# The second batch's query, key and value projections as three fp32r products, with the second batch's first norm moved earlier

## The chip, the cores and the metric

The kernel runs on one NeuronCore of a Trainium2 chip. The metric is the time of one execution on the device in microseconds (us). The kernel before takes 509.13 us (median of 3 runs, 508.78 to 510.15). The engines are TensorE (PE in the profile, its weight loads PEld), VectorE (DVE), ScalarE (ACT), GpSimd (POOL) and SyncE (SP, whose queue issues DMAs).

## The reference

One transformer layer with conditioning, all in fp32: B = 2 batches, S = 1024 tokens, D = 256 features, 16 heads of 16 features, a feed-forward part of F = 1024.

```
xn = modulate(layernorm(x) * ln1_w + ln1_b, split(t_emb @ wt_attn + bt_attn))
q, k, v = xn @ wq + bq, xn @ wk + bk, xn @ wv + bv        # per head
attn = softmax(q @ k^T / sqrt(16));  x = x + (attn @ v) @ wo + bo
xn = modulate(layernorm(x) * ln2_w + ln2_b, split(t_emb @ wt_ffn + bt_ffn))
out = x + gelu(xn @ w1 + b1) @ w2 + b2
```

## The kernel before

Tokens lie in 16 tiles of 128; four tiles make a group `tg` of 512 tokens, so groups 0 and 1 are batch 0, groups 2 and 3 batch 1. Each engine has one instruction stream; engines wait for each other by semaphores that count.

The work is cut into pieces. `T` transposes the normalised input of one group and one half of the features (four fp32 transposes on TensorE) and ScalarE reads the result from PSUM, applies the modulation and writes `xn_t` (L846). `Q` and `K` of block `k` (128 features; blocks 0 and 1 are batch 0, 2 and 3 batch 1) and of half `tgl` of the tokens take two pieces, each one fp32 product of a 128x128 weight with 512 columns (L666). The profile counts an fp32 product as two matmuls. `V` of a group and a pair of tiles takes two pieces, each two fp32 products with 256 columns (L677). ScalarE reads all of these out of PSUM (L852, L856).

Scores must be accurate, so Q and K are split afterwards into a high part, rounded to fp32r, and a low part, the difference (`split`, L1002 on VectorE for block 0, L517 on GpSimd for the other blocks). DMAs gather the parts per pair of heads into `stack` (`load_head`, L404), and one fp32r product over 48 rows gives a score tile. The feed-forward part does its products as three fp32r products of high and low parts (`three_products`, L742).

The order is: a head (`head_work`, L185) that normalises batch 0 and projects it; then a loop of steps `s` from -13 to 127. `LEAD` is 13: in step `s` TensorE makes the four score tiles ("M", L752) of unit `s + 13`, of which VectorE takes the negated row maxima (L1032, `tile_max`), and from step -2 on the four transposed score tiles ("E", L764) of step `s + 2`, which ScalarE exponentiates into `probs` (L876), and from step 0 on the products with V ("PV", L780). A unit is 128 queries of one pair of heads against all keys, a pair has 8 units. The maxima of a pair are transposed ("turn", L684), stored by two DMAs of SP (L463) as one more row of `stack`, and wait at step 8p - 2 for the first "E" of pair p.

The steps -13 to -3 are called the ramp. They have no "E", and so the list `early` (L199) is put there, three pieces a step: the rest of block 1 and all of batch 1 (32 pieces). After the last step comes a tail with the rest of the layer.

At build time `plan()` (L288) walks through TensorE's order with a rough cost for each piece and gives each item the PSUM bank that is free first by that reckoning. It writes no order; it only names banks, and the order in which ScalarE and VectorE read follows TensorE's.

The norm of batch 1: VectorE takes `moments` and `variances` of groups 2 and 3 after it has split block 0; ScalarE takes both square roots (`deviation`) just ahead of reading ("Q", 1, 0); VectorE inverts both (`deviations`) after `modulation(1)`; GpSimd then normalises both groups (L421, eight tiles) and goes on to split block 1, once all loads of the first four pairs have landed.

Of the kernel before, what the change touches and what calls it, by code (L numbers as in the profile page):

```python
# [7 lines left out]
ACT = mybir.ActivationFunctionType  # L8
# [3 lines left out]
P = 128  # L12
# [10 lines left out]
def layer_program(nc, x, cond, ln1_w, ln1_b, ln2_w, ln2_b, wq, bq, wk, bk, wv, bv, wo, bo,  # L23
# [31 lines left out]
    with ExitStack() as ctx:  # L55
# [47 lines left out]
        with ExitStack() as first_use:  # L103
            def sb1(name, shape, dt):
# [23 lines left out]


        sums_sb = [w[:, :, :].rearrange("p c d -> p (c d)")[:, 0:2 * TB * VW].rearrange("p (t h w) -> p t h w", t=TB, h=2)  # L130
                   for w in (wq_sb, wk_sb)]
# [29 lines left out]
            sem("stats2_step"), sem("var2_ready"), sem("std2_ready"), sem("rstd2_ready"))  # L161
        minus_half_made = sem("minus_half_made")
        xhat2_ready = sem("xhat2_ready")
        hid_high_ready, hid_ready = sem("hid_high_ready"), sem("hid_ready")
# [123 lines left out]
        def plan():  # L288
# [27 lines left out]
            for s in range(-LEAD, STEPS):  # L316
                unit, step, seen = s + LEAD, s + AHEAD, 0
                banks = range(7) if s < 0 else range(8)
                for token in sequence(s):
# [6 lines left out]
                    elif token[0] == "Z":  # L326
                        clock["pe"] += 0.2 + 0.9 * token[1] / 512.0
                    elif token == "turn":
                        visit(turned_in[s] + (0,), 0.4, banks)
                    elif token == "W":  # L330
                        for piece in side_work[s]:
                            visit(piece, 0.9 if piece[0] in "QKVO" else 0.5, banks)
                    else:
                        kind, couple = token
                        if kind == "M":
                            visit(("M", unit) + divmod(couple, 2) + (0,), 0.13, banks)
                        else:
                            visit(("E", step, SCORE_ORDER[couple], 0), 0.13, banks)
                            seen += 1
# [160 lines left out]
        def _(pool):  # L500
# [111 lines left out]
        def _(pe):  # L612
# [30 lines left out]
            def side_piece(kind, *rest):  # L643
# [14 lines left out]
                elif kind in "QK":  # L658
                    _, k, tgl = item
                    b, c = divmod(k, DC)  # L660
                    tokens = slice(tgl * 512, (tgl + 1) * 512)
                    pe.wait_ge(*finished(("T", 2 * b + tgl, piece)))
                    if piece == 0:
                        pe.wait_ge(wqk_in, 32)
                    feats = slice(c * P, (c + 1) * P)
                    mm = nc.tensor.matmul(to, (wq_sb if kind == "Q" else wk_sb)[:, piece, feats],  # L666
                                          xn_t[:, piece, tokens], start=(piece == 0), stop=(piece == DC - 1))
                    if piece == DC - 1:
                        mm.then_inc(act_psum, 1)
                elif kind == "V":  # L670
                    _, tg, pr = item
                    token = ((4 * tg + 2 * pr + piece) % TB) * P
                    if piece == 0:
                        pe.wait_ge(*finished(("T", tg, DC - 1)))
                        pe.wait_ge(wv_in, 16)
                    for k in range(DC):
                        last = nc.tensor.matmul(to[:, piece * D:(piece + 1) * D], xn_t[:, k, token:token + P],  # L677
                                                wv_sb[:, k, :], start=(k == 0), stop=(k == DC - 1))
                    if piece == 1:
# [149 lines left out]
        def _(act):  # L829
# [10 lines left out]
            def read_bank(item):  # L840
# [3 lines left out]
                if kind == "T":  # L844
                    b, tokens = which // 2, slice((which % 2) * 512, (which % 2) * 512 + 512)
                    nc.scalar.activation(xn_t[:, part, tokens], src, ACT.Identity, bias=mod_add[:, 0, part, b:b + 1],  # L846
                                         scale=mod_mul[:, 0, part, b:b + 1]).then_inc(act_done, 1)
                elif kind in "QK":
# [40 lines left out]
            for item in closed_in(head_work, "scalar"):  # L889
                if item == ("T", 0, 1):  # L890
                    deviation(1)
                if item == ("Q", 0, 0):
                    act.wait_ge(cols_ready, 2)
                if item == ("V", 0, 0):
                    act.wait_ge(v_ones_made, 1)
                if item == ("V", 1, 0):

                    act.wait_ge(ones_made, 2)
                    act.wait_ge(full_split, 4)
                    load_head(act, 0, 1, HALVES[1])  # L900
                if item == ("Q", 1, 0):
                    deviation(2)
                    deviation(3)

# [45 lines left out]
        def _(dve):  # L950
# [74 lines left out]
            for tg in (2, 3):  # L1025
                deviations(tg)

# [127 lines left out]
```

## Time and profile before

| | |
|---|---|
| median of 3 runs | 509.13 us (508.78 to 510.15) |
| profiled execution | 510.7 us, span 508.7 us, TensorE clock 0.997 of full |
| TensorE busy | 500.3 us, 98% of the span |
| VectorE busy | 400.9 us, 79% |
| ScalarE busy | 339.2 us, 67% |
| GpSimd busy | 157.7 us, 31% |
| chain that ended last | TensorE 94%, L666 (Q and K) 6%, L677 (V) 3% |

The span goes from the first to the last instruction; the other 2.0 us of the profiled execution lie around it. Rows of a timeline give start and length in us, the engine, the line, the operation, and in brackets the idle time before it with what ended it. Matmuls overlap: the distance from one row's start to the next says what a piece costs, not its length.

### The profile page before, as it was taken

The numbers are of one execution on the slowest core, as the hardware profiler recorded it, in microseconds if no ns is written. First come the engines' busy times: TensorE is split into PE (matmuls) and PEld (weight loads), VectorE is DVE, ScalarE is ACT, GpSimd is POOL, SyncE is SP. The second block draws the span as 40 slices with busy tenths as digits, with TensorE's granted clock in tenths as the row PEclk, the third lists the DMA queues.
The fourth block names the chain that finished last, engine by engine and source line by source line (L and its number), as shares of the span: only waits on it lengthen the run. The fifth ranks groups of instructions, "written<-read, shape, count | busy, mean of one in ns | idle before, by whom it ended". The sixth has DMA issues, their size and how long they took to land.

```text
span 508.7 us, 9199 instructions
## 1 busy us (share of the span) xinstructions
PE 500.3 (98%) x3520; PEld 258.6 (51%) x3520; DVE 400.9 (79%) x741; ACT 339.2 (67%) x631; POOL 157.7 (31%) x148
## 2 busy tenths in 40 slices
PE   7999999999999999999999999999999999999997
PEld 4565453334333343334334444343334289898987
DVE  7367789999999999999999899999980067566271
ACT  1443348888888888888886768989898851413040
POOL 3033810112022571020824908921120701930000
PEclk9999999999999999999999999999999999999999
DMA  8269100325135053152253505050000000101011
GB/s 269 61 95 134 43 1 2 38 28 63 21 45 63 3 64 48 18 62 26 41 89 141 62 2 63 2 64 1 2 2 1 1 1 1 43 1 41 1 42 43
DMA packets 12559, 21.97 MB, mean 43 GB/s; under 512 B 2274, under 2 KB 8964, under 8 KB 12036
## 3 DMA queue, kind: packets, MB, share of 16 engines
q1 hardware_dynamic: 11564, 20.14, 23.8%
q10 hardware_dynamic: 952, 1.25, 0.9%
q8 instruction: 28, 0.46, 0.4%
q14 instruction: 15, 0.12, 0.1%
HBM read 6.57 MB, written 2.10 MB: 17 GB/s over the span
## 4 chain that ended last, share of the span: by engine, by line
PE 94%; DMA 2%; DVE 1%; SPq 1%; ACT 1%; issue 1%; ACTq 0%
PE psum L780 25%; PE psum L752 23%; PE psum L744 18%; PE psum L764 10%; PE psum L666 6%; PE psum L711 3%; PE psum L677 3%; PE psum L690 2%; DVE neg_half L1032 1%; DMA full<-in_L_cond_bv 1%; PE psum L617 1%; PE psum L655 1%; PE psum L700 1%; PE psum L719 1%; DMA stack<-neg_max_t 1%; PE psum L684 1%
## 5 line engine op out<-in xcount | busy, mean ns | idle before, releaser
L1032 DVE TENSOR_REDUCE neg_half<-psum 128x1 f32<-128x512 f32 x512 | 316.0, 679 | 19.2 <-PE psum L752 17.3
L876 ACT ACTIVATE probs<-psum 128x512 f32<-128x512 f32 x512 | 272.7, 600 | 47.4 <-PE psum L764 46.8
L764 PE MATMUL psum<-stack 49*128 49x512 f32 x512 | 182.5, 450 | 0.1
L752 PE MATMUL psum<-stack 48*128 48x512 f32 x512 | 176.8, 443 | 0.7 <-DMA stack<-neg_max_t 0.7
L780 PE MATMUL psum<-probs,v_sb 128*17 128x256 f32 (+1 forms) x1496 | 146.6, 464 | 0.2 <-ACT probs L876 0.2
L752 PEld LDWEIGHTS psum<-stack 48*128 48x128 f32 x512 | 77.9, 185 | 116.3 <-DVE neg_half L1032 58.0
L764 PEld LDWEIGHTS psum<-stack 49*128 49x128 f32 x512 | 80.1, 184 | 15.2 <-ACT probs L876 12.4
L546 POOL TENSOR_TENSOR rsum<-wq_sb,minus_one 128x16 f32<-128x16 f32 x8 | 23.3, 2910 | 115.7 <-ACT wq_sb L864 115.7
L884 ACT ACTIVATE hid_full<-psum,cols 128x512 f32<-128x512 f32 x32 | 21.7, 689 | 51.5 <-PE psum L744 51.5
L780 PEld LDWEIGHTS psum<-probs,v_sb 128*17 128x17 f32 x1496 | 24.8, 95 | 57.4 <-issue 29.1
L744 PE MATMUL psum<-w_high,stack 128*128 128x256 f32 x256 | 47.0, 283 | 0.0
L546 POOL TENSOR_TENSOR rsum<-wk_sb,minus_one 128x16 f32<-128x16 f32 x7 | 20.3, 2907 | 80.2 <-ACT wk_sb L864 80.2
L744 PE MATMUL psum<-xn_of,w_high 128*128 128x512 f32 x128 | 41.1, 402 | 0.0
L744 PEld LDWEIGHTS psum<-w_high,stack 128*128 128x128 f32 x256 | 40.2, 192 | 0.2
L744 PE MATMUL psum<-w_low,stack 128*128 128x256 f32 x128 | 36.2, 283 | 0.0
L1070 DVE TENSOR_TENSOR x_sb<-psum,x_sb 128x256 f32<-128x256 f32 x16 | 6.0, 425 | 30.0 <-PE psum L744 30.0
L744 PEld LDWEIGHTS psum<-xn_of,w_high 128*128 128x128 f32 x128 | 23.5, 188 | 5.4 <-issue 0.5
L1108 DVE TENSOR_TENSOR stack<-hid_full,stack 128x512 fp32r<-128x512 f32 x32 | 24.8, 775 | 1.1
L744 PE MATMUL psum<-xn_of,w_low 128*128 128x512 f32 x64 | 25.2, 394 | 0.0
L744 PEld LDWEIGHTS psum<-w_low,stack 128*128 128x128 f32 x128 | 24.5, 192 | 0.2
L1106 DVE CAST stack<-hid_full 128x512 fp32r<-128x512 f32 x32 | 15.7, 490 | 9.3 <-ACT hid_full L884 9.3
L1056 DVE RECIPROCAL rsum<-psum 128x16 f32<-128x16 f32 x1 | 0.3, 257 | 27.9 <-PE psum L690 27.9
(89 smaller groups left out, 400.4 us busy)
## 6 DMA issues: line engine op xcount, KB each, us to landing
stack<-parts SPq DMA_DIRECT2D x90, 128.0 KB, 4.4
w_sb<-in_L_cond_w SPq DMA_DIRECT2D x2, 1024.0 KB, 8.9
out_dram<-x_sb SPq DMA_DIRECT2D x8, 256.0 KB, 2.2
x_sb<-in_x SPq DMA_DIRECT2D x3, 512.0 KB, 6.9
stack<-parts SPq DMA_DIRECT2D x9, 64.0 KB, 2.5
x_sb<-in_x ACTq DMA_DIRECT2D x1, 512.0 KB, 3.4
attn<-in_L_cond_wt_attn ACTq DMA_DIRECT2D x1, 512.0 KB, 6.2
attn<-in_L_cond_wt_ffn SPq DMA_DIRECT2D x1, 512.0 KB, 8.1
```

The costliest lines, as they stand in the source:

```text
L546: nc.gpsimd.tensor_tensor(rs, sums_sb[p % 2][:, :, :, HD], minus_one[:, :, :], ALU.pow).then_inc(rsum_ready, 1)
L666: mm = nc.tensor.matmul(to, (wq_sb if kind == "Q" else wk_sb)[:, piece, feats], xn_t[:, piece, tokens], start=(piece == 0), stop=(piece == ...
L677: last = nc.tensor.matmul(to[:, piece * D:(piece + 1) * D], xn_t[:, k, token:token + P], wv_sb[:, k, :], start=(k == 0), stop=(k == DC - 1))
L744: mm = nc.tensor.matmul(to, w[a], act[b], start=first and i == 0, stop=last and i == 2)
L752: nc.tensor.matmul(psum[:, bank["M", unit, side, h], :], stack_side(p, h, KS, 0)[:, qc * P:(qc + 1) * P], stack_side(p, h, KS, 1)[:, side ...
L764: nc.tensor.matmul(psum[:, bank["E", step, j], :], stack_side(p, h, KS + 1, 1)[:, kc * P:(kc + 1) * P], queries[:, half, :, :], start=True ...
L780: last = nc.tensor.matmul(psum[32 * j:32 * j + VW, bank["S", p], queries], v_sb[:, b, kc, c * (H // DC) + head + j % 2, :], probs[:, step ...
L876: nc.scalar.activation(probs[:, step % PROBS, j, :], psum[:, bank["E", step, j], :], ACT.Exp, scale=SCALE).then_inc(act_done, 1)
L884: nc.scalar.activation(hid_full[:, n % 4, :], psum[:, bank["H", tg, f], :], ACT.Gelu, bias=cols[:, B1 + f:B1 + f + 1]).then_inc(hid_full_r ...
L1032: nc.vector.tensor_reduce(neg_half[:, p % 2, side, TB * h + qc:TB * h + qc + 1], psum[:, bank["M", unit, side, h], :], axis=AX_X, op=ALU.m ...
L1106: nc.vector.tensor_copy(hid_high[:, f, :], hid_full[:, n % 4, :]).then_inc(hid_high_ready, 1)
L1108: nc.vector.tensor_tensor(hid_low[:, f, :], hid_full[:, n % 4, :], hid_high[:, f, :], ALU.subtract).then_inc(hid_ready, 1)
```

## The change

Five things change; lines are those of the kernel before.

Q, K and V of batch 1 (24 of the 32 pieces of `early`) are made as three fp32r products each, of high and low parts of the weights (in `w1_high`, `w1_low`, not in use yet) and of `xn` (in `xn2_of_1`, not in use yet, over the memory of `probs`). A Q or K piece issues three fp32r matmuls with 512 columns in place of one fp32 product, a V piece six with 256 columns in place of two.

ScalarE writes each `T` of batch 1 twice, once into `xn_t` and once, rounded, into the high part. GpSimd gets the split of the three weights (three CASTs and three subtractions on 128x512) and four subtractions for the low parts of `xn`.

The norm of batch 1 goes into the head: VectorE takes moments and variances of group 2 ahead of the first two splits of block 0, and its reciprocal, then those of group 3, behind them; ScalarE takes the square roots ahead of V(0, 0) and V(0, 1). GpSimd's order is: normalise group 2, split Q's and K's weights, normalise group 3, split V's weights, low parts of groups 2 and 3, then as before.

The list `early` gets another order: both `T` of group 2 come first, and the first piece of block 2 comes in the third step with group 3's `T`.

`plan()` reckons 0.7 for batch 1's and for the head of the loop's Q, K, V pieces in place of 0.9.

```diff
+        xn_parts = xn2_of_1
+        w_parts = {side: [w[:, :, i * D:(i + 1) * D] for w in (w1_high, w1_low)] for i, side in enumerate("QKV")}
...
-        early = (pieces(("Q", 1, 1), ("T", 2, 0), ("T", 2, 1)) + projections(2, 0) +
-                 pieces(("V", 2, 0), ("V", 2, 1), ("K", 1, 1), ("T", 3, 0), ("T", 3, 1)) + projections(2, 1) +
-                 projections(3, 0) + projections(3, 1) + pieces(("V", 3, 0), ("V", 3, 1)))
+        early = (pieces(("T", 2, 0), ("T", 2, 1), ("Q", 1, 1), ("K", 1, 1), ("T", 3, 0), ("T", 3, 1)) +
+                 projections(2, 0) + projections(3, 0) + pieces(("V", 2, 0), ("V", 2, 1)) +
+                 projections(2, 1) + projections(3, 1) + pieces(("V", 3, 0), ("V", 3, 1)))
+        early_whole = pieces(("Q", 1, 1), ("K", 1, 1))
...
-                            visit(piece, 0.9 if piece[0] in "QKVO" else 0.5, banks)
+                            visit(piece, 0.9 if piece[0] == "O" or piece in early_whole else 0.7 if piece[0] in "QKV" else 0.5, banks)
...
+            def split_weights(side):
+                i, w = "QKV".index(side), {"Q": wq_sb, "K": wk_sb, "V": wv_sb}[side]
+                pool.wait_ge(*((wv_in, 16) if side == "V" else (wqk_in, 32)))
+                high, low = w_parts[side]
+                nc.gpsimd.tensor_copy(high, w[:, :, :]).then_inc(qkv_high, 1)
+                pool.wait_ge(qkv_high, i + 1)
+                nc.gpsimd.tensor_tensor(low, w[:, :, :], high, ALU.subtract).then_inc(qkv_split, 1)
...
+            def second_part(tg):
+                tokens = slice((tg % 2) * 512, (tg % 2) * 512 + 512)
+                for c in range(DC):
+                    pool.wait_ge(*finished(("T", tg, c)))
+                    nc.gpsimd.tensor_tensor(xn_parts[:, 1, c, tokens], xn_t[:, c, tokens],
+                                            xn_parts[:, 0, c, tokens], ALU.subtract).then_inc(xn_split, 1)
+            normalise(2)
+            split_weights("Q")
+            split_weights("K")
+            normalise(3)
+            split_weights("V")
+            second_part(2)
+            second_part(3)
...
+                        pe.wait_ge(xn_split, DC * tgl + piece + 1)
+                        if piece == 0:
+                            pe.wait_ge(qkv_split, 2)
+                        mm = three_products(to, [w[:, piece, feats] for w in w_parts[kind]],
+                                            [xn_parts[:, n, piece, tokens] for n in range(2)],
+                                            piece == 0, piece == DC - 1)
...
+                        if piece == 0:
+                            pe.wait_ge(xn_split, DC * (tg % 2) + DC)
+                            pe.wait_ge(qkv_split, 3)
+                        for k in range(DC):
+                            last = three_products(to[:, piece * D:(piece + 1) * D],
+                                                  [xn_parts[:, n, k, token:token + P] for n in range(2)],
+                                                  [w[:, k, :] for w in w_parts["V"]], k == 0, k == DC - 1)
...
+                    for to in [xn_t] + [xn_parts[:, 0]] * b:
+                        last = nc.scalar.activation(to[:, part, tokens], src, ACT.Identity, bias=mod_add[:, 0, part, b:b + 1],
+                                                    scale=mod_mul[:, 0, part, b:b + 1])
+                    last.then_inc(act_done, 1)
...
                 if item == ("V", 0, 0):
+                    deviation(2)
                     act.wait_ge(v_ones_made, 1)
+                if item == ("V", 0, 1):
+                    deviation(3)
...
                 if item == ("Q", 1, 0):
-                    deviation(2)
-                    deviation(3)
...
             normalise(1)
-            for item in block_items(0):
+            moments(2)
+            variances(2)
+            for item in block_items(0)[:2]:
                 split(item)
-            for tg in (2, 3):
-                moments(tg)
-                variances(tg)
+            deviations(2)
+            moments(3)
+            variances(3)
+            for item in block_items(0)[2:]:
+                split(item)
+            deviations(3)
             modulation(1)
-            for tg in (2, 3):
-                deviations(tg)
```

## Rows read from the trace of the kernel before

**Rows 1.** Windows: length; busy (count) of PE, PEld, DVE, ACT, POOL; clock, DMA, GB/s.
```profile
35.75:71.31 35.56, 35.45 (x136) 17.79 (x135) 27.37 (x46) 12.32 (x18) 20.34 (x25) 1.00 0.43 72
...
92.00:112.00 20.00, 20.00 (x175) 7.91 (x173) 19.77 (x35) 17.47 (x35) 3.56 (x2) 1.00 0.32 41
```

**Rows 2.** Waits, 34 to 72 and 72 to 420 us: total us, times, longest.
```profile
DVE neg_half L1032 <- PE psum L752: 10.6, 11, 3.0
...
DVE neg_half L1032 <- PE psum L752: 6.7, 21, 0.6
```

**Rows 3.** Timeline of VectorE in the ramp.
```profile
36.28 2.48 DVE L1032 TENSOR_REDUCE neg_half<-psum 128x1 f32<-128x512 f32 x4 [2.97 <-PE psum L752]
...
64.76 0.27 DVE L1049 CAST neg_max_t<-psum 16x128 fp32r<-16x128 f32 x1
...
69.25 7.18 DVE L1032 TENSOR_REDUCE neg_half<-psum 128x1 f32<-128x512 f32 x11 [0.96 <-PE psum L752]
```

**Rows 4.** Timeline of TensorE in the ramp.
```profile
35.75 0.73 PE L752 MATMUL psum<-stack 48*128 48x512 f32 x4
...
38.51 0.63 PE L655 MATMUL psum<-ident,attn 128*128 128x128 f32 x4
39.07 0.73 PE L752 MATMUL psum<-stack 48*128 48x512 f32 x4
...
40.22 1.02 PE L666 MATMUL psum<-xn_t,wq_sb 128*128 128x512 f32 x2
41.08 1.02 PE L666 MATMUL psum<-xn_t,wk_sb 128*128 128x512 f32 x2
...
61.83 0.73 PE L752 MATMUL psum<-stack 48*128 48x512 f32 x4
...
68.72 0.73 PE L752 MATMUL psum<-stack 48*128 48x512 f32 x4
...
71.31 0.50 PE L752 MATMUL psum<-stack 48*128 48x512 f32 x1
```

**Rows 5.** Timeline of TensorE in the tail: products of three.
```profile
421.06 0.63 PE L744 MATMUL psum<-xn_of,w_high 128*128 128x512 f32 x2
...
421.76 0.63 PE L744 MATMUL psum<-xn_of,w_high 128*128 128x512 f32 x2
...
424.12 0.40 PE L744 MATMUL psum<-w_high,stack 128*128 128x256 f32 x2
...
424.48 0.40 PE L744 MATMUL psum<-w_high,stack 128*128 128x256 f32 x2
```

**Rows 6.** Timelines of GpSimd and ScalarE.
```profile
33.52 9.65 POOL L421 TENSOR_SCALAR attn<-x_sb,mean_var,rstd 128x256 f32<-128x256 f32 x8 [28.00 <-DVE rstd L969]
52.66 0.61 POOL L521 CAST parts<-full 128x512 fp32r<-128x512 f32 x1 [9.48 <-DMA stack<-parts]
53.36 1.27 POOL L523 TENSOR_TENSOR parts<-full,parts 128x512 fp32r<-128x512 f32 x1
...
22.08 0.59 ACT L856 COPY v_sb<-psum 128x512 f32<-128x512 f32 x1 [0.63 <-PE psum L677]
...
39.17 0.78 ACT L846 ACTIVATE xn_t<-psum,mod_add,mod_mul 128x512 f32<-128x512 f32 x1
```

**Rows 7.** Timelines of GpSimd and VectorE where both work on SBUF.
```profile
439.72 1.49 POOL L523 TENSOR_TENSOR xn_of<-full,xn_of 128x512 fp32r<-128x512 f32 x1
...
440.09 1.67 DVE L1108 TENSOR_TENSOR stack<-hid_full,stack 128x512 fp32r<-128x512 f32 x1
```

**Rows 8.** VectorE's first and last split of block 0; DMA busy tenths, 20 to 36 us.
```profile
19.34 0.43 DVE L1006 CAST parts<-full 128x512 fp32r<-128x512 f32 x1 [4.07 <-ACT full L852]
...
26.84 0.69 DVE L1008 TENSOR_TENSOR parts<-full,parts 128x512 fp32r<-128x512 f32 x1
...
DMA  0000000375586595510000889984000079896999
```

**Rows 9.** The longest trip of a row of maxima, in the chain of waits.
```profile
168.66 3.69 DMA stack<-neg_max_t
```

More of the change, by code:

```diff
@@ L162, in layer_program @@
         minus_half_made = sem("minus_half_made")
+        qkv_high, qkv_split, xn_split = sem("qkv_high"), sem("qkv_split"), sem("xn_split")
         xhat2_ready = sem("xhat2_ready")
@@ L508, in _, with normalise @@
             pool.wait_ge(ones_made, 2)
+            def split_weights(side):
[5 more added lines that the diff above has]
+                nc.gpsimd.tensor_tensor(low, w[:, :, :], high, ALU.subtract).then_inc(qkv_split, 1)
             pool.wait_ge(xhat_ready, TB)
-            for tg in (2, 3):
+            def normalise(tg):
                 pool.wait_ge(rstd_ready, tg + 1)
@@ L661, in side_piece @@
                     tokens = slice(tgl * 512, (tgl + 1) * 512)
-                    pe.wait_ge(*finished(("T", 2 * b + tgl, piece)))
-                    if piece == 0:
-                        pe.wait_ge(wqk_in, 32)
                     feats = slice(c * P, (c + 1) * P)
-                    mm = nc.tensor.matmul(to, (wq_sb if kind == "Q" else wk_sb)[:, piece, feats],
-                                          xn_t[:, piece, tokens], start=(piece == 0), stop=(piece == DC - 1))
+                    if b == 0:
+                        pe.wait_ge(*finished(("T", 2 * b + tgl, piece)))
+                        if piece == 0:
+                            pe.wait_ge(wqk_in, 32)
+                        mm = nc.tensor.matmul(to, (wq_sb if kind == "Q" else wk_sb)[:, piece, feats],
+                                              xn_t[:, piece, tokens], start=(piece == 0), stop=(piece == DC - 1))
+                    else:
+                        pe.wait_ge(xn_split, DC * tgl + piece + 1)
[4 more added lines that the diff above has]
+                                            piece == 0, piece == DC - 1)
                     if piece == DC - 1:
@@ L672, in side_piece @@
                     token = ((4 * tg + 2 * pr + piece) % TB) * P
[L673 to L678, printed above, removed]
+                    if tg < TG // B:
+                        if piece == 0:
+                            pe.wait_ge(*finished(("T", tg, DC - 1)))
+                            pe.wait_ge(wv_in, 16)
+                        for k in range(DC):
+                            last = nc.tensor.matmul(to[:, piece * D:(piece + 1) * D], xn_t[:, k, token:token + P],
+                                                    wv_sb[:, k, :], start=(k == 0), stop=(k == DC - 1))
+                    else:
+                        if piece == 0:
+                            pe.wait_ge(xn_split, DC * (tg % 2) + DC)
+                            pe.wait_ge(qkv_split, 3)
+                        for k in range(DC):
+                            last = three_products(to[:, piece * D:(piece + 1) * D],
+                                                  [xn_parts[:, n, k, token:token + P] for n in range(2)],
+                                                  [w[:, k, :] for w in w_parts["V"]], k == 0, k == DC - 1)
                     if piece == 1:
@@ L1018, in _ @@
             normalise(1)
-            for item in block_items(0):
+            moments(2)
+            variances(2)
+            for item in block_items(0)[:2]:
                 split(item)
-            for tg in (2, 3):
-                moments(tg)
-                variances(tg)
+            deviations(2)
[4 more added lines that the diff above has]
+            deviations(3)
             modulation(1)
-            for tg in (2, 3):
-                deviations(tg)
             def tile_max(unit, side, h):
```

2 lines of the change are left out of this document (removed).

## The prediction

> **What bounds the kernel now.** I read the page's table first, then busy time by stretch, the waits of VectorE, the timelines of TensorE and VectorE in the ramp, and last those of GpSimd and ScalarE, which the change loads. The page alone says that TensorE is busy for 98% of the span, but a matmul's row in this trace is longer than its distance to the next, so that share hides who waits for whom. The stretches tell it better. In one pair of the loop VectorE works 19.77 of 20 us [rows 1]: there VectorE's four row maxima a step set the pace, and TensorE fits in. In the ramp it is the other way round: VectorE works only 27.37 of 35.56 us [rows 1]. Its waits for score tiles sum to 10.6 us in 11 times, of which 3.0 is before its first tile, so 7.6 us of idle time lie between its reductions; in all the rest of the kernel such waits are 6.7 us in 21 times [rows 2]. From 69.25 us on it has eleven reductions without a gap [rows 3]. So the reader is to see this: the ramp ends when TensorE has done its pieces, VectorE has 7.6 us of room in it, and whatever the ramp loses is passed on to a loop that VectorE paces and to a tail that TensorE fills. Nothing in loop or tail goes by an event outside this order: loads, maxima and divisions are all released by steps.
>
> **The change part by part.** The products first. The ramp's eleven steps run from 35.75 to 71.31, 35.56 us [rows 4]. An fp32 product with 512 columns costs the distance from 40.22 to 41.08, 0.86 us [rows 4]. Two steps with three such pieces take 68.72 - 61.83 = 6.89, so one takes 3.445, of which 3 x 0.86 are pieces and 0.865 the four score tiles with the switch between kinds. The last step of the ramp, with two V pieces, takes 71.31 - 68.72 = 2.59, less 0.865 that is 0.86 for a V piece. A three-product piece with 512 columns costs 421.76 - 421.06 = 0.70, and one with 256 columns 424.48 - 424.12 = 0.36 [rows 5], so a new V piece, with two of these, 0.72. These rows have the same shapes and kinds as the new pieces. Sixteen Q and K pieces give 16 x 0.16 = 2.56, eight V pieces 8 x 0.14 = 1.12, together 3.68 us. The pieces of block 1 stay as they are.
>
> The Trainium skill ("FP8 and Floating Point Precision", section "TensorE Precision Notes") says that true fp32 is four passes through the array. By that, three products would cost three quarters of an fp32 one, an estimate of 0.645 in place of 0.70, and the saving would be 5.2 us, not 3.7. The row of 0.70 decides for me, but the rule gets a place among the rivals.
>
> The order of pieces. Now the first T of group 2 waits for GpSimd: eight tiles from 33.52 in 9.65 us [rows 6] means four at 38.35, and the T starts at 38.51 [rows 4]. Without a wait the first step would take 0.865 + 2 x 0.86 + about 0.5 for a T (38.51 to 39.07 less a switch) = 3.1, and it takes 39.07 - 35.75 = 3.32. So 0.2 us go, since the norm will be done some 10 us earlier. Ramp: 35.56 - 3.68 - 0.2 = 31.68, and step -2 begins at 67.43, 3.9 us earlier.
>
> What VectorE makes of it. Its four maxima take 2.48 and begin 0.53 behind the step (69.25 against 68.72) [rows 3, 4]. New steps take 0.865 + 3 x 0.70 = 2.97 to 3.0, still longer than 2.48, so VectorE stays behind no more than before, until the last: step -3 is now 0.865 + 1.44 = 2.30, shorter than 2.48. It begins at 65.13, VectorE works from 65.66 to 68.14, and its unbroken run then starts 71.73 - 68.14 = 3.6 us earlier than now (71.73 is 69.25 + 2.48). That is the gain I take: 3.6 us, the 3.9 less what VectorE can't follow. Its idle time in the ramp should fall from 7.6 to 4.
>
> GpSimd. It gets three splits of weights and four subtractions: CAST 0.61 and subtraction 1.27 [rows 6], 3 x 1.9 + 4 x 1.27 = 10.8 us, and begins earlier. ScalarE reads V(0, 0) at 22.08 after 0.63 idle [rows 6], room for the square root of group 2, so the norm can start at about 22. Then 4.8 (group 2), 3.8 (Q, K), 4.8 (group 3), 1.9 (V) bring it to 37.3. T of group 3 is issued at 35.75 + 2.7 + 3.45 + 0.7 = 42.6 and needs group 3's norm, at 35.4. The first three-product piece, at some 43.5, needs the low part of T(2, 0): ScalarE, from the end of the T at some 37.1, writes it by 38.6 (two reads of 0.78) [rows 6], GpSimd subtracts until 39.9. That leaves 3.6 us of slack, the tightest of the new waits. Queued on TensorE behind it would be the ramp's score tiles and all that follow, so a delay beyond 3.6 us costs its full length. Group 3's parts come at about 47.5 and are needed in step -7, after 53. GpSimd's split of block 1 starts at 52.66 now, held 9.48 us by the loads of the first four pairs [rows 6]; the added work is over by 48, inside that wait. If the cover were gone, the split would still have until the loads of pair 4, behind step 7.
>
> ScalarE. Four more reads of 0.78, 3 us, in a stretch where it works 12.32 of 35.56 us [rows 1]: nothing, unless a PSUM bank is wanted meanwhile. No row shows a bank held for two reads. Bounds: 0, and 4 x 0.78 = 3.1 us if each were waited for in full. I take 0, because seven banks serve four score tiles and one or two pieces a step, and the two T of a step are followed by pieces that need one new bank; the other end goes to a rival. The two square roots in the head lie in ScalarE's idle time, and those ahead of Q(1, 0) vanish, also in idle time. No DMA is added.
>
> VectorE in the head: moments of group 2 move ahead of the first splits, into the gap of 4.07 us that ends at 19.34 [rows 8], those of group 3 into the next gap. The new thing is that GpSimd now works on SBUF while VectorE splits the second half of block 0. In the tail a VectorE subtraction that met one of GpSimd took 1.67 us against 0.69 [rows 7, 8], 0.98 more. The four operations of these two splits could each wait so: bounds 0 and 4 x 0.98 = 3.9 us; I take 2. Behind them hang the loads of the first pair's second half: the last split ends at 27.53 and the DMA engines fall idle at 31.2 (slice 28 of 0.4 us from 20) [rows 8], 3.7 us later. With 2 us more that is 33.2, with 3.9 it is 35.1; the first score tiles want them at 35.75 [rows 4]. So it costs nothing at either bound, but it uses up nearly all the slack at one. The later loads slide with it by 2 to 4 us; those of the second pair are wanted after 59.
>
> The Trainium skill ("SBUF — State Buffer", section "Who interferes with whom") speaks against the change here: a VectorE instruction with two SBUF inputs, or a copy in a two-port mode, and a GpSimd one lock each other out for a whole instruction. The trace agrees, with the 1.67 us above. By the rule each of the four waits for at most one GpSimd instruction, and its sum is no other than the upper bound.
>
> The maxima of pair 0. Step -5 will begin at 65.13 - 3.0 - 2.97 = 59.2; VectorE has turned them 3.20 behind that step (64.76 + 0.27 - 61.83) [rows 3, 4], at 62.4, and step -2 wants them at 67.4: 5.0 us. The longest trip seen is 3.69 behind its issue [rows 9], which leaves 1.3 us for the issue itself. Hidden.
>
> plan() names other banks. The same items end the ramp in the same order, so the loop should meet the same pattern with other names: 0.
>
> **Sum.** 3.6 us off the profiled execution: 510.7 - 3.6 = 507.1, its span 508.7 - 3.6 = 505.1. The profiled execution is 1.6 above the median of the runs, so the median becomes 509.13 - 3.6 = 505.5.
>
> **The rivals.** First, three products cost three quarters of an fp32 one, 0.645 a piece and 0.65 for V: 24 x 0.215 = 5.2, with the 0.2 of the wait and less 0.4 that VectorE can't follow, 5.0: 504.1. For it: weight loads beside other matmuls might hide better than in the tail. Against it: the 0.70 repeats without a gap. 0.10.
>
> Second, the ramp's steps are held by banks: T's second read, or a late tile of VectorE (the step leaves it only 0.5 us). At most 3.1 us are lost, half of it is 1.5: 507.0. For it: VectorE's tiles free their banks just before the next step wants them. 0.11.
>
> Third, no change: something other than VectorE paces the loop, so that the earlier start is taken back: 509.1. Against it: 19.77 of 20 us. 0.07.
>
> Fourth, on the other side: the banks as named now make VectorE wait in the loop. The place is the first score tile of a pair, where the sums of the pair hold one more bank; the price is the longest such wait seen in the loop, 0.6 us [rows 2], once in each of 16 pairs, 9.6 us: 509.13 - 3.6 + 9.6 = 515.1. It decides from 0.32 us a pair (3.6 + 1.5 over 16). For it: the banks are named by a rough reckoning whose costs change. Against it: the relative order does not. 0.05.
>
> Fifth, the split in the head is held longer than bounded, so that the first score tiles wait. It would need more than 4.5 us to cost anything, and more than 8.1 to eat the gain. 0.01.
>
> **How the numbers follow.** A run of this kernel can be told from no change by about 0.3%, 1.5 us, so faster means below 507.6. The main case has 0.66, its own range 504.8 to 506.4. Faster: 0.66 + 0.10 + 0.07 of the second rival = 0.83. Same: 0.04 of the second, the third's 0.07 = 0.11. Slower: 0.06. The range goes down to the first rival, 503.8, and up to 508.0, most of what banks can take; outside are the third, fourth and fifth (0.13) and edges.
>
> **What would show it.** The step -2 at 67.4 instead of 71.31; the distance of two Q or K pieces 0.70; steps of the ramp of 3.0 us; idle time of VectorE in the ramp near 4 us; VectorE in a pair of the loop still busy for 19.8 of 20 us. The splits of the second half of block 0 longer than 0.43 and 0.69, with the first score tiles still at 35.75. T of group 2 without a wait. The prediction is wrong if TensorE waits for GpSimd's low parts in the third step, if the first score tiles move past 36, or if a pair of the loop gets longer.

## The result, and the profile after

The changed kernel takes 506.26 us (median of 9 runs, 504.91 to 507.83) against 509.13 before (median of 9 runs, 507.50 to 510.61). The ratio is 0.9945, 95% interval 0.9924 to 0.9967: 2.8 us faster, between 1.7 and 3.9. The prediction was 505.5, its range 503.8 to 508.0: 3.6 us were to be gained, and 2.9 came between the medians.

The profiled execution of the changed kernel takes 506.26 us, its span 504.4 us against 508.7, 4.3 less. So the two profiles differ by more than the two medians, and the spans have to be cut into stretches before anything is read from them. The first cut is busy time by stretch, with the columns of [rows 1]: the ramp, and one pair of the loop.

```profile
34.34:67.47 33.13, 32.05 (x166) 20.86 (x165) 27.32 (x45) 14.89 (x22) 20.70 (x25) 1.00 0.49 78
92.00:112.00 20.00, 20.00 (x181) 7.93 (x173) 19.82 (x36) 17.47 (x35) 3.56 (x2) 1.00 0.33 41
```

Against [rows 1], the ramp takes 33.13 us in place of 35.56, with the same work for VectorE (27.32 against 27.37), and the pair of the loop is what it was (19.82 of 20.00 us of VectorE). ScalarE has 2.6 us more in the ramp, the second reads of T.

The four stretches of both profiles, from the timelines of TensorE, in us:

| | before | after | difference |
|---|---|---|---|
| start to Q(0, 0) | 15.79 | 14.38 | -1.41 |
| Q(0, 0) to the first score tiles | 19.96 | 19.96 | 0 |
| ramp, first score tiles to step -2 | 35.56 | 33.13 | -2.43 |
| step -2 to the end | 437.39 | 436.93 | -0.46 |

The first line is not the change's. Nothing ahead of Q(0, 0) on TensorE was altered, and that time moved between 13.15 and 16.07 us over the profiles of all kernels below, and between 14.38 and 16.07 for the changed kernel alone. The granted clock shows why. This is the row of busy time for 11 to 13 us, the clock in the third column from the end, for the kernel before and then for the changed one:

```profile
11.00:13.00 2.00, 1.69 (x8) 1.66 (x9) 0.98 (x10) 0.30 (x1) 0.00 (x0) 0.62 1.10 359
```

```profile
11.00:13.00 2.00, 1.44 (x10) 1.26 (x11) 0.98 (x10) 0.51 (x1) 0.00 (x0) 1.00 1.09 356
```

In the profile of before the clock stood at the lower level, 1.2 GHz, for part of this stretch (mean 0.62), in the other at the full 2.4 GHz. The last 12 matmuls ahead of Q(0, 0) are the same in both and begin with these transposes, before and then after:

```profile
11.47 1.97 PE L655 MATMUL psum<-ident,attn 128*128 128x128 f32 x8
```

```profile
11.73 1.09 PE L686 MATMUL psum<-ident,attn 128*128 128x128 f32 x8
```

They took 4.32 us before (mean clock 0.60) and 2.65 after (1.00); the difference is 1.67 us, of which the later start in the changed kernel takes back 0.26. The last line of the table varies from 436.73 to 437.63 over all profiles, without a pattern; for the changed kernel alone it was 436.93 and, in a second profile (e10), 437.62. So 2.43 us, the ramp, is what the two profiles can say of the change, and it lies near the 2.87 between the medians.

The steps of the ramp say where it was made and where it was lost. First score tiles of a step on TensorE, changed kernel:

```profile
40.44 0.73 PE L800 MATMUL psum<-stack 48*128 48x512 f32 x4
...
42.83 0.97 PE L800 MATMUL psum<-stack 48*128 48x512 f32 x4
44.64 0.73 PE L792 MATMUL psum<-xn_of,w_high 128*128 128x512 f32 x2 [0.84 <-ACT xn_of L896]
...
46.94 0.73 PE L800 MATMUL psum<-stack 48*128 48x512 f32 x4
...
49.90 0.73 PE L800 MATMUL psum<-stack 48*128 48x512 f32 x4
```

A step with three new Q or K pieces takes 49.90 - 46.94 = 2.96 us; with fp32 it took 3.44 [rows 4]. But step -10 takes 46.94 - 42.83 = 4.11, and its second row has the reader's clue in brackets: 0.84 us idle, ended by ScalarE's write of `xn_of`, the high part of a T. Its score tiles were held as well, 0.97 us in place of 0.73. In the timelines that follow, the steps of the ramp are read in this way.

| step | -13 | -12 | -11 | -10 | -9 | -8 | -7 | -6 | -5 | -4 | -3 | sum |
|---|---|---|---|---|---|---|---|---|---|---|---|---|
| before | 3.32 | 2.96 | 3.44 | 3.45 | 3.02 | 3.01 | 3.44 | 3.44 | 3.44 | 3.45 | 2.59 | 35.56 |
| after | 2.54 | 3.56 | 2.39 | 4.11 | 2.96 | 3.00 | 2.98 | 2.96 | 3.38 | 2.98 | 2.27 | 33.13 |

By the prediction's own prices, step -10 and step -5 should take 2.97 us each. The turn in step -5 adds nothing of its own when it needn't wait: before, the step with it took the same 3.44 as its neighbours, and in e6 below it took 2.97. The excess is 1.14 and 0.41 us, together 1.55, and the ramp missed its forecast of 31.68 by 1.45; the other steps came out 0.1 us shorter in sum than the forecast needs.

### The profile page after: what moved, and what is told of

Its sections match the earlier page's. It is cut to its first block, busy times and chain, and to the rows that moved or that the text cites. A ratio compares the mean times of both kernels' runs of the same rounds, so it can differ in the third digit from the quotient of the medians.

```text
span 504.4 us, 9277 instructions
## 1 busy us (share of the span) xinstructions
PE 496.0 (98%) x3552; PEld 260.7 (52%) x3552; DVE 401.7 (80%) x741; ACT 341.5 (68%) x635; POOL 169.3 (34%) x158
## 3 DMA queue, kind: packets, MB, share of 16 engines
q1 hardware_dynamic: 11564, 20.14, 24.1%
## 4 chain that ended last, share of the span: by engine, by line
PE 95%; DMA 1%; ACT 1%; SPq 1%; DVE 1%; issue 0%; ACTq 0%
PE psum L828 26%; PE psum L800 24%; PE psum L792 21%; PE psum L812 11%; PE psum L759 3%; PE psum L698 3%; PE psum L738 2%; PE psum L717 1%; DMA full<-in_L_cond_bv 1%; PE psum L748 1%; PE psum L648 1%; PE psum L767 1%; PE psum L686 1%; PE psum L732 1%; SPq L450 1%; DVE neg_half L1087 0%
## 5 line engine op out<-in xcount | busy, mean ns | idle before, releaser
L792 PE MATMUL psum<-xn_of,w_high 128*128 128x512 f32 x160 | 51.8, 405 | 0.8 <-ACT xn_of L896 0.8
L792 PEld LDWEIGHTS psum<-xn_of,w_high 128*128 128x128 f32 x160 | 28.9, 188 | 8.7 <-issue 1.9
L792 PE MATMUL psum<-xn_of,w_low 128*128 128x512 f32 x80 | 31.6, 395 | 0.0
```

Of the source, the lines that this page charges most:

```text
L792: mm = nc.tensor.matmul(to, w[a], act[b], start=first and i == 0, stop=last and i == 2)
```

## The experiments

The kernels e1 to e7 were executed once each, so nothing is read from their times, and only the stretches of their profiles are compared.

**e1: T read once.** Is step -10 held by the second read?

```diff
-                    for to in [xn_t] + [xn_parts[:, 0]] * b:
+                    for to in [[xn_t], [xn_parts[:, 0]]][b]:
```

> The changed kernel, but ScalarE reads each T of batch 1 once, into the high part alone; the fp32 copy of batch 1 is left out, so the low parts are of other data. Theory A (T's second read holds its PSUM bank, and step -10 waits for it): the wait of 0.84 us in step -10 goes, the step takes 3.0 us in place of 4.1, and the ramp (first score tiles to step -2) 33.1 - 1.1 = 32.0 us. Rival B (the wait comes from the switch from fp32 to fp32r, or from GpSimd's low parts): step -10 stays at 4.1 and the ramp at 33.1.

Step -10 took 2.96 us and the ramp 32.35. Theory A holds for step -10; rival B falls, since the switch of kinds and GpSimd's subtractions were still there. (e2 shows the same with no work left out.) But the ramp lost only 0.78 us, not 1.1, because step -5 went from 3.38 to 3.82. So a second wait sits there, and it varies. VectorE and GpSimd in e1, around step -5:

```profile
56.71 2.48 DVE L1087 TENSOR_REDUCE neg_half<-psum 128x1 f32<-128x512 f32 x4 [0.49 <-PE psum L800]
59.23 1.19 DVE L1093 TENSOR_TENSOR neg_max<-neg_half 128x16 fp32r<-128x16 f32 x1
...
59.10 1.28 POOL L554 TENSOR_TENSOR parts<-full,parts 128x512 fp32r<-128x512 f32 x1
```

VectorE's combination of the two halves of the maxima is an operation on 16 elements a partition. It took 1.19 us, and it ends at 60.42, with GpSimd's subtraction (60.38). TensorE's turn waits for it.

**e2: bank names that know the second read.** The same theory without leaving out work: `plan()` now reckons 1.4 for the read of a T of batch 1.

```diff
-                    clock[who] = start + (0.0 if who == "hidden" else READ.get(item[0], 0.6))
-                    free[bank[item]] = start + READ.get(item[0], 0.6) + BACK
+                    read = 1.4 if item[0] == "T" and item[1] >= 2 else READ.get(item[0], 0.6)
+                    clock[who] = start + (0.0 if who == "hidden" else read)
+                    free[bank[item]] = start + read + BACK
```

> The changed kernel with plan() told that a T of batch 1 is read for 1.4 and not 0.6; nothing else differs, only banks get other names. Theory A: K(2, 0) gets a bank that is free, step -10 takes 3.0 to 3.1 us, the ramp 32.0 to 32.1. Rival B (ScalarE itself is late, whatever the bank): the ramp stays at 33.1. A third outcome, the ramp shorter but pairs of the loop longer than 20.1 us, would say that other names cost in the loop.

Step -10 took 3.21 us and the ramp 32.20, each 0.1 above what theory A said and far from rival B; the time from step -2 on was 437.09, so the third outcome did not come. Only names of banks differ from the changed kernel. There, by `plan()`, K(2, 0) was given bank 3, which T(3, 1) had in the step before, and the third score tile of the step bank 4, of T(3, 0). The chain of waits of the changed kernel shows what that meant:

```profile
41.80 0.78 ACT xn_t L896
42.58 0.67 ACT xn_of L896
43.25 0.67 ACT xn_t L896
43.92 0.68 ACT xn_of L896
44.59 0.04 issue
44.64 2.38 PE psum L792 x9
```

Four reads one behind the other, 2.8 us, of which the last releases the bank. The planner reckoned 0.6 for each T and so took the two banks for the first to be free. Now K(2, 0) has the bank of an older score tile. The 0.24 us left in step -10 is the fourth score tile, which still has T(3, 0)'s bank.

**e3: fp32 products again.** How much of the ramp is the products' saving?

```diff
-                        mm = three_products(to, [w[:, piece, feats] for w in w_parts[kind]],
-                                            [xn_parts[:, n, piece, tokens] for n in range(2)],
-                                            piece == 0, piece == DC - 1)
+                        mm = nc.tensor.matmul(to, (wq_sb if kind == "Q" else wk_sb)[:, piece, feats],
+                                              xn_t[:, piece, tokens], start=(piece == 0), stop=(piece == DC - 1))
...
-                            last = three_products(to[:, piece * D:(piece + 1) * D],
+                            last = nc.tensor.matmul(to[:, piece * D:(piece + 1) * D], xn_t[:, k, token:token + P],
...
```

> The changed kernel with everything kept (norm early, order, splits, waits, banks), but Q, K and V of batch 1 as fp32 products again. If the three products save 0.16 and 0.14 us a piece and nothing else matters, the ramp takes 33.1 + 3.7 = 36.8 us, or up to 1 less where the wait in step -10 is hidden no longer or less. If the products' saving is not what moved the ramp (order and early norm did), it stays below 35.6.

The ramp took 36.32 us, within the 35.8 to 36.8 expected, 3.19 more than with the three products and 0.76 more than before. So everything else that the change brings costs the ramp 0.76 us in sum, and the products bring 3.19 in this surrounding. In the seven steps where nothing waits in either (-11, -9 to -6, -4, -3) the difference is 0.16 + 0.47 + 0.45 + 0.46 + 0.48 + 0.47 + 0.32 = 2.81 for 18 pieces, where 0.16 and 0.14 a piece give 2.72. Steps -10 and -5, with three pieces each, gained 0.31 and 0.06 rather than 0.48: part of their saving went into waiting for things that do not get faster with TensorE.

**e4: only the norm early.** Of the change, only the order of VectorE and ScalarE in the head, put into the kernel before.

```diff
...
-            for item in block_items(0):
+            moments(2)
+            variances(2)
+            for item in block_items(0)[:2]:
                 split(item)
-            for tg in (2, 3):
-                moments(tg)
-                variances(tg)
+            deviations(2)
+            moments(3)
+            variances(3)
+            for item in block_items(0)[2:]:
+                split(item)
+            deviations(3)
             modulation(1)
-            for tg in (2, 3):
-                deviations(tg)
```

> The kernel before with only the norm of batch 1 taken to the head (VectorE, ScalarE; GpSimd as it was but released earlier). The first T of group 2 no longer waits: the ramp goes from 35.56 to about 35.35, everything else as before. A rival: the norm on GpSimd meets VectorE's splits of block 0, the last split ends up to 4 us later and the first score tiles start later than 19.96 us behind Q(0, 0).

The ramp took 35.29 us, 0.27 less, and step -13 took 3.02 in place of 3.32. The first T starts straight behind the Q pieces:

```profile
35.77 1.98 PE L666 MATMUL psum<-xn_t,wq_sb 128*128 128x512 f32 x4
37.60 0.60 PE L655 MATMUL psum<-ident,attn 128*128 128x128 f32 x4
```

The rival did not come: Q(0, 0) to the first score tiles took 19.99 us. Beside GpSimd's norm, VectorE's last split grew by 0.15 us, from 0.69 to 0.84.

**e5: the turn last in step -5.** On top of e2.

```diff
-            if TURN_AT == 4 and s in turned_in:
+            if TURN_AT == 4 and s in turned_in and s >= 0:
                 line.append("turn")
             line.append("W")
+            if s < 0 and s in turned_in:
+                line.append("turn")
```

> e2 with the turn of pair 0's maxima put behind the three pieces of step -5, in place of behind the score tiles. Theory A (in step -5 TensorE stands before the turn, for ScalarE's read of Q(2, 1) and for VectorE's negated maxima, which the shared SBUF port holds up): step -5 goes from 3.39 to about 3.1 us (three products' pieces, score tiles and the turn), the ramp from 32.2 to 31.9, and step -2 waits for nothing new, since VectorE takes the turned maxima only after the tiles of step -5 anyway. Rival: the later turn makes the row of maxima late for step -2, whose start or first exponentials move by 0.5 us or more.

Step -5 took 3.07 us as expected, but step -4 took 3.19 in place of 2.99, so the ramp went from 32.20 to 32.06 only. What was spared at the turn was mostly asked for one step later: VectorE was still held up, and the score tiles of step -4, which took 0.94 us in place of 0.73, need the banks that it has not read. The rival (the row of maxima late) did not show; the rest took 437.02.

**e6: GpSimd's additions of bo later.** The changed kernel with the eight additions behind the first division.

```diff
             split_block(1)
-            add_bo(0)
...
-            for p in range(4):
+            divide(0)
+            add_bo(0)
+            for p in range(1, 4):
                 divide(p)
```

> The changed kernel with GpSimd's eight additions of bo behind the first division, so that GpSimd is idle when VectorE combines the maxima of pair 0. Theory (shared port): VectorE's combination takes 0.2 to 0.3 us in place of 0.73, and step -5 about 3.2 in place of 3.38; if the last subtraction of GpSimd's split still lies beside it, it stays above 0.7. Rival (another cause for 0.73 us): it stays as it is with GpSimd idle.

VectorE's combination took 0.18 us and step -5 2.97, the ramp 32.75:

```profile
58.87 1.28 POOL L554 TENSOR_TENSOR parts<-full,parts 128x512 fp32r<-128x512 f32 x1
60.09 0.12 POOL L608 MEMSET minus_one<- 128x16 f32 x1
...
60.06 0.18 DVE L1094 TENSOR_TENSOR neg_max<-neg_half 128x16 fp32r<-128x16 f32 x1
```

So with GpSimd hardly in its way the combination is short and the step costs its pieces alone, less than the 3.2 expected. It does not settle the cause by itself, since here the last subtraction of the split happened to end just as VectorE arrived; e9 does.

**e7: a product more.** Does the ramp's time go on to the end?

```diff
                         for piece in side_work[s]:
                             side_piece(*piece)
+                        if s == -8:
+                            zero_sums(1)
```

> The changed kernel with one fp32 product of 512 columns of zeros more at the end of step -8, 0.86 us of TensorE's time. If what TensorE saves in the ramp goes on to the end one for one, step -8 takes 3.86 us, step -2 comes 0.86 us later behind the first score tiles (34.0 us), and the time from step -2 to the end stays 437.0 +- 0.3. If the loop has room of its own, the rest gets shorter by as much and the time between first score tiles and end stays.

Step -8 took 3.86 us, exactly 0.86 more than 3.00. The ramp took 33.65, 0.52 more and not 0.86, and the rest 437.13. The rest is 0.2 longer, not shorter, so no sign that the loop gave anything back; but two profiles of one kernel differ by 0.69 there, so this run alone would not show a return of 0.5. All twelve profiles together do better: the ramp went from 31.61 to 36.32 us, and the rest was 436.73 at the shortest ramp and 437.63 at the longest. Inside the ramp, step -5 took 3.02 in place of 3.38. VectorE's combination took 0.40 us there (58.57 to 58.97) in place of 0.73: what it loses depends on where it falls among GpSimd's operations, and 0.86 us later it fell well. So the expectation of 34.0 was missed by that wait, not by the loop.

**e8: all together.** e5, and one T in each of the steps -13 to -10.

```diff
-        early = (pieces(("T", 2, 0), ("T", 2, 1), ("Q", 1, 1), ("K", 1, 1), ("T", 3, 0), ("T", 3, 1)) +
-                 projections(2, 0) + projections(3, 0) + pieces(("V", 2, 0), ("V", 2, 1)) +
+        p20 = projections(2, 0)
+        early = (pieces(("T", 2, 0), ("Q", 1, 1), ("T", 2, 1), ("K", 1, 1), ("T", 3, 0)) + p20[:2] +
+                 pieces(("T", 3, 1)) + p20[2:] + projections(3, 0) + pieces(("V", 2, 0), ("V", 2, 1)) +
```

> All together: bank names that know the two reads, the turn last in step -5, and one T in each of the steps -13 to -10 in place of two in steps -13 and -11. Theory A: no step of the ramp waits; the sum of pieces is 11 x 0.865 + 4 x 0.5 + 4 x 0.86 + 16 x 0.70 + 8 x 0.72 = 31.9 us less some tenths, and the ramp takes 31.5 to 31.9 us, against 33.1 of the changed kernel and 35.6 of before; the median 507.9 - 1.4 - 0.3 or 1.2 to 1.6 below the changed kernel's 506.3, a ratio to before of 0.991 to 0.993. Rival: VectorE, whose four maxima take 2.48 us, becomes the bound in the even steps and the ramp stays above 32.3.

The steps are 2.97, 2.97, 2.65, 2.65, 3.15, 2.99, 2.98, 2.97, 3.07, 3.38, 2.27, together 32.05, between the 31.9 of theory A and the 32.3 of the rival, so both missed. The first four hold no wait of T, but step -4 has taken over the wait of step -5, with 1.13 us for its score tiles in place of 0.73. A part of the rival is there too: in steps of 2.65 us VectorE is idle for only 0.17 and 0.16 us between its maxima of 2.48, and the score tiles of step -9 took 0.92, which makes that step 3.15 (3.14 in e9). The median was 504.36 us (6 runs), ratio to before 0.9926 (0.9898 to 0.9954). VectorE and GpSimd around step -5, and the score tiles of step -4:

```profile
57.12 1.17 DVE L1097 TENSOR_TENSOR neg_max<-neg_half 128x16 fp32r<-128x16 f32 x1
58.21 2.47 DVE L1091 TENSOR_REDUCE neg_half<-psum 128x1 f32<-128x512 f32 x4
60.60 0.27 DVE L1108 CAST neg_max_t<-psum 16x128 fp32r<-16x128 f32 x1
...
56.96 1.29 POOL L558 TENSOR_TENSOR parts<-full,parts 128x512 fp32r<-128x512 f32 x1
...
60.10 1.13 PE L804 MATMUL psum<-stack 48*128 48x512 f32 x4
```

**e9 and e10: GpSimd held at that moment, and the changed kernel again.**

```diff
-                for item in block_items(k):
+                for i, item in enumerate(block_items(k)):
+                    if k == 1 and i == 2:
+                        pool.wait_ge(neg_ready, 1)
                     split(item)
```

> e8 with one wait more: GpSimd holds the third and fourth split of block 1 until VectorE has combined the maxima of pair 0. Theory (shared port): in e8 VectorE's combination took 1.17 us beside GpSimd's subtraction, and the score tiles of step -4 waited for VectorE; with GpSimd idle it takes 0.2 to 0.3, step -4 goes from 3.38 to 3.0 and the ramp from 32.05 to 31.6 to 31.7. The splits held are needed only for pair 4, so the rest stays 437.0 +- 0.3. Rival (VectorE is late anyway, by its 2.48 us of maxima a step): the ramp stays at 32.0.

> The changed kernel once more, on the same chip as e9. Its ramp should be 33.1 us again, its time behind step -2 437.0 +- 0.3; the time of Q(0, 0) may differ by up to 2.5 us from run to run with the granted clock, as it did between the kernels so far (13.2 to 15.9). Its median should be 1.3 to 1.6 us above that of e9 where both have runs at a clock of 0.999 or more, and 2.0 to 2.9 below before.

In e9 the ramp took 31.61 us, step -4 2.96, and VectorE's combination 0.17, with GpSimd idle until it was done:

```profile
58.95 0.17 DVE L1099 TENSOR_TENSOR neg_max<-neg_half 128x16 fp32r<-128x16 f32 x1
...
59.19 0.61 POOL L556 CAST parts<-full 128x512 fp32r<-128x512 f32 x1 [2.89 <-DVE neg_max L1099]
```

The one edit between e8 and e9 is GpSimd's wait, so the 1.17 us and the step that followed are GpSimd's doing. The rest took 436.73. In e10 the ramp took 33.14 us, the same as the first time to 0.01, with step -10 at 4.12 and step -5 at 3.37, and Q(0, 0) began 1.69 us later than in the first profile. Its rest was 437.62, outside the 437.0 +- 0.3 expected: what lies behind step -2 varies by more than I had allowed for.

The medians: e9 505.00 (6 runs), ratio 0.9915 (0.9889 to 0.9941); e10 505.85 (11 runs), ratio 0.9951 (0.9927 to 0.9974). The intervals of the two overlap. e10 is 2.9 below before, as expected at the edge. The runs list the granted clock, and between runs with the same clock the times part better (before: the 27 runs taken beside e5 to e10; changed: the 9 of the result and the 11 of e10):

| mean granted clock of the run | before | changed | e8 | e9 |
|---|---|---|---|---|
| 0.999 or more | 507.98 (15 runs) | 505.57 (14) | 504.06 (4) | 503.56 (3) |
| 0.997 or less | 510.00 (12) | 507.93 (6) | 506.75 (2) | 505.70 (3) |

These are medians of few runs, chosen after the fact. Before against changed gives 2.4 and 2.1 us, close to the ramp's 2.43; e9 is 2.0 and 2.2 below the changed kernel where its ramp is 1.5 shorter and 1.3 to 1.6 were expected; the other 0.5 no profile explains. e9 has the lowest ratio to before and the shortest ramp of the kernels run; its median of all six runs lies above that of e8, and between these two the runs do not decide.

## Why the prediction was right, and where it was not

**The number.** 506.26 lies within the range, and within the main case's own 504.8 to 506.4 by only 0.14 us. The gain is 2.4 to 2.9 us and not 3.6, and the mechanism was in part that of the second rival, which had 0.11: the ramp's steps are held, by T's second read among others, at a price put at 1.5 us, and the ramp missed its forecast by 1.45. Step -2 was to begin at 67.4 and began at 67.47. That is luck: the start of this profile was 1.41 us shorter than that of before, for the clock, and made up for what the ramp had lost.

**What bounds it: right.** TensorE set the ramp's pace and the loop passed the ramp's time on. A pair of the loop has 19.82 us of VectorE in 20, as forecast; so the third rival (no gain) and the fourth (new waits in the loop) are out. The rest behind step -2 stayed within 436.7 to 437.6 us in all twelve profiles, with ramps from 31.6 to 36.3 us. e7's added product changed it by 0.2, less than two profiles of one kernel differ.

**The pieces' prices: right.** 0.70 for a Q or K piece and 0.72 for a V piece were read from the tail and held in the ramp: steps of 2.96 where 2.97 was reckoned, 3.00 for one piece and two of V, where 3.0 was reckoned, and 2.27 for 2.30. The first rival, three quarters of an fp32 product, is out: three such pieces would have made a step of 2.80. Of the 3.68 us for 24 pieces, e3 shows 2.81 (2.72 by the prices) on the 18 pieces that can be seen alone, and 3.19 over the whole ramp, since two steps lost part of theirs to waits.

**The wait for GpSimd's norm: right.** 0.2 reckoned, 0.27 measured (e4).

**The head: right in its result, too large in a term.** I took 2 us for VectorE's splits beside GpSimd's norm and bounded it by 3.9. It was 0.16: the last of the four operations took 0.85 in place of 0.69. GpSimd's norm lost more:

```profile
20.71 5.69 POOL L427 TENSOR_SCALAR attn<-x_sb,mean_var,rstd 128x256 f32<-128x256 f32 x4 [15.19 <-PE psum L717]
...
30.20 4.86 POOL L427 TENSOR_SCALAR attn<-x_sb,mean_var,rstd 128x256 f32<-128x256 f32 x4
```

Four tiles took 5.69 us beside VectorE and 4.86 alone. As forecast it cost nothing: Q(0, 0) to the first score tiles is 19.96 us in both.

**ScalarE's second read of T: the step that failed.** I took 0 because "the two T of a step are followed by pieces that need one new bank", and gave the second rival, with its half of 3.1 us, a chance of 0.11. It cost 1.14 us in the changed kernel (step -10), 0.78 of the ramp when taken away alone (e1) and 0.93 when only the names were mended (e2). The mistake in this term was to count banks and not to ask which ones: there was a free bank, but `plan()` had fixed the name beforehand on a read of 0.6 us, and the kernel waits for the name. The text on the planner treated it as harmless for the loop, which it was, and passed over the ramp.

**Step -5: not in the sum at all, 0.41 us.** The place was in view: I reckoned when the turned maxima would be ready for step -2, and found 5 us, but not that TensorE's turn itself stands in line behind VectorE's last combination. The rows of the changed kernel, VectorE and then TensorE:

```profile
58.93 0.73 DVE L1093 TENSOR_TENSOR neg_max<-neg_half 128x16 fp32r<-128x16 f32 x1
59.59 2.47 DVE L1087 TENSOR_REDUCE neg_half<-psum 128x1 f32<-128x512 f32 x4
...
58.84 0.73 PE L800 MATMUL psum<-stack 48*128 48x512 f32 x4
59.81 0.27 PE L732 MATMUL psum<-ident,neg_max 128*16 128x128 f32 x1 [0.24 <-DVE neg_max L1093]
```

And those of the kernel before, VectorE, GpSimd and TensorE:

```profile
61.44 0.29 DVE L1038 TENSOR_TENSOR neg_max<-neg_half 128x16 fp32r<-128x16 f32 x1
...
60.29 5.52 POOL L536 TENSOR_TENSOR x_sb<-x_sb,bo_all 128x256 f32<-128x256 f32 x8
...
62.49 0.28 PE L684 MATMUL psum<-ident,neg_max 128*16 128x128 f32 x1
```

Before, VectorE had combined the maxima at 61.73 and the turn came at 62.49, 0.76 later, behind the score tiles. Now the score tiles are done at 59.5 and the combination, which took 0.73 us, at 59.66; the turn begins at 59.81. Shorter steps took the room, and GpSimd's operations beside it took the rest: in e6, with steps as short and a combination of 0.18 us, the turn does not wait. The operation meets the rule of the Trainium skill ("SBUF — State Buffer", section "Who interferes with whom") that I had weighed for the head, where it proved to cost 0.16. It bit at a place that I had not looked at, on an operation of 16 elements. The traces agree with the rule: in e1, e2, e5 and e8 the small operation (1.19, 0.76, 0.98 and 1.17 us) ends within 0.1 us of the end of the GpSimd subtraction beside it, and in e9, with GpSimd idle, it takes 0.17.

**What VectorE can't follow, 0.3 us: not decided.** From the first score tiles to the start of VectorE's unbroken run it is 31.40 us (65.74 - 34.34) against 33.50 before, 2.1 less, where step -2 moved by 2.43. That is the 0.3 that was forecast, but the rest of the kernel varies by more from profile to profile.

**Idle time of VectorE in the ramp** was to fall from 7.6 to 4 us. It fell to 5.2:

```profile
DVE neg_half L1087 <- PE psum L800: 7.9, 8, 2.7
```

That is 7.9 less the 2.7 ahead of the first tile. In e9, with 6.4 less 2.7, it is 3.7.

**The sum.** 3.6 us forecast, 2.9 between the medians and 2.4 in the ramp. For step -2 itself 3.88 were forecast, and the 1.45 us that are missing are those of step -10 and step -5; the 3.6 had 0.3 off for VectorE's pace already. The profiled executions differ by 4.4 (510.7 to 506.26), which looks like more than was forecast: 1.4 of it is the start, where the clock differed.

## What to carry to other kernels

Where banks or buffers are named ahead by a rough reckoning of time, every edit that makes a reader take longer has to be told to the reckoning too, even if the reader has idle time: the wait is for the name, not for the capacity. And when one engine's steps are made shorter, look at each step for the operation that used to have a few tenths to spare, not only at the transfers: here it was a 16-element operation behind a port that two engines share. To compare two profiles that differ by less than 1%, cut the spans at points that both share, and compare the stretches that the change touches.

## What the runs showed of the hardware

The start of the kernel differed by up to 2.9 us from profile to profile: Q(0, 0) began between 13.15 and 16.07 us over twelve profiles. In four of them (the changed kernel's first, e2, e7 and e8) the granted clock was 1.00 from 8 to 16 us, and Q(0, 0) began at 13.15 to 14.38; in the other eight it was between 0.53 and 0.84 in both 11 to 13 and 13 to 16 us, and Q(0, 0) began at 14.97 to 16.07. From 8 to 11 us, before it fell, TensorE had worked 1.56 to 2.37 of the 3 us in those eight and 2.60 to 2.77 in those four. In e5 and e9 the lower clock still lay on the first product of Q(0, 0), which took 1.24 and 1.04 us in place of 0.86, and the way from there to the first score tiles 20.35 and 20.14 us in place of 19.96.

A 16-element operation of VectorE with two inputs in SBUF took 0.17 us with GpSimd idle (e9). Beside GpSimd's subtractions and additions it took anything from 0.17 (e3) and 0.29 (before) to 0.40 (e7), 0.53 (e4), 0.73 (the changed kernel, twice) and 1.19 us (e1), by how much of GpSimd's operation was left when it began: in all ten profiles it ended within 0.1 us of the end of one of these, each addition taken as an eighth of the row of eight.

An fp32r product with 512 columns and 128 rows takes 0.233 us from start to start when each has its own weights (0.70 for three), in the ramp as in the tail; an fp32 one takes 0.86.
